# Transformer block with routed experts: four accumulation banks, mixing matrices from three engines, stores from two

**Trace summary.** The page is one execution under the profiler, slowest core; times in us unless marked ns, Lnnn a source line. Parts: engine busy times, 40 slices in busy tenths (PEclk is TensorE's granted clock), DMA queues, the critical chain, the costliest instruction groups (busy, mean ns, idle before and its releaser), DMA issues.

```text
span 2200.1 us, 36134 instructions
## 1 busy us (share of the span) xinstructions
PE 2088.3 (95%) x11458; PEld 1788.5 (81%) x11458; DVE 1441.4 (66%) x1738; ACT 1038.4 (47%) x1373; POOL 387.3 (18%) x211
## 2 busy tenths in 40 slices
PE   9998999999999899999998999999999999889996
PEld 7887788787898788788788888787888988668996
DVE  4665778876455577887646567888664576755454
ACT  3433555654344365554524445556442354753333
POOL 3543124441000013344000001344300000000000
PEclk9999999999999899999999999999999999999998
DMA  4222656542563766553266486565327567865733
GB/s 171 67 76 97 214 188 204 182 162 87 174 184 127 238 211 201 198 204 125 87 206 196 137 250 210 184 215 177 106 77 226 158 211 249 312 202 155 223 125 106
DMA packets 227861, 380.61 MB, mean 173 GB/s; under 512 B 82148, under 2 KB 147684, under 8 KB 225636
## 3 DMA queue, kind: packets, MB, share of 16 engines
q1 hardware_dynamic: 226532, 369.99, 52.3%
q0 software_dynamic: 1152, 8.39, 1.1%
HBM read 344.77 MB, written 33.55 MB: 172 GB/s over the span
## 4 chain that ended last, share of the span: by engine, by line
PE 62%; DVE 13%; issue 8%; ACT 7%; POOL 5%; DMA 3%; SPq 1%; DVEq 0%; ACTq 0%; POOLq 0%
PE banks L691 18%; PE banks L692 17%; PE banks L693 17%; DVE w_lo_t L1350 6%; POOL scratch L643 3%; ACT w_hi_t L1073 3%; PE banks L799 2%; PE banks L800 2%; DMA raw<-in_adapter_w 2%; PE banks L817 2%; DVE row_max L1402 1%; DVE scratch L1398 1%; POOL raw L633 1%; DVE row_sum L1406 1%; POOL raw L632 1%
## 5 line engine op out<-in xcount | busy, mean ns | idle before, releaser
L1350 DVE TENSOR_TENSOR w_lo_t<-raw,w_hi_t 128x1024 fp32r<-128x1024 f32 x552 | 716.7, 1320 | 77.7 <-ACT w_hi_t L1073 66.2
L1073 ACT ACTIVATE w_hi_t<-raw 128x1024 fp32r<-128x1024 f32 x552 | 568.5, 1054 | 307.8 <-PE banks L693 245.2
L691 PE MATMUL banks<-ha_hi,w_hi_t 128*128 128x512 f32 (+1 forms) x1536 | 571.0, 372 | 29.1 <-DVE ha_lo L1350 13.9
L693 PE MATMUL banks<-ha_hi,w_lo_t 128*128 128x512 f32 (+1 forms) x1536 | 560.2, 365 | 0.0
L692 PE MATMUL banks<-ha_lo,w_hi_t 128*128 128x512 f32 (+1 forms) x1536 | 560.0, 365 | 0.0
L691 PEld LDWEIGHTS banks<-ha_hi,w_hi_t 128*128 128x128 f32 x1536 | 294.4, 192 | 84.2 <-issue 26.4
L693 PEld LDWEIGHTS banks<-ha_hi,w_lo_t 128*128 128x128 f32 x1536 | 294.4, 192 | 40.8
L692 PEld LDWEIGHTS banks<-ha_lo,w_hi_t 128*128 128x128 f32 x1536 | 294.9, 192 | 37.6
L691 PE MATMUL banks<-yy,w_hi_t 128*128 (+1 forms) x768 | 263.6, 343 | 20.7 <-issue 11.5
L692 PE MATMUL banks<-yy,w_hi_t 128*128 (+1 forms) x768 | 260.0, 339 | 0.7 <-issue 0.7
L693 PE MATMUL banks<-yy,w_lo_t 128*128 (+1 forms) x768 | 259.6, 338 | 0.0
(11 more groups left out here) (144 smaller groups left out, 2719.5 us busy)
## 6 DMA issues: line engine op xcount, KB each, us to landing
raw<-in_adapter_w SPq DMA_DIRECT2D x232, 512.0 KB, 4.5
raw<-in_w SPq DMA_DIRECT2D x192, 512.0 KB, 3.5
qk_land<-in_wq SPq DMA_DIRECT2D x32, 512.0 KB, 5.4
qk_land<-in_wk SPq DMA_DIRECT2D x32, 512.0 KB, 5.9
raw<-in_wv SPq DMA_DIRECT2D x32, 512.0 KB, 4.1
raw<-in_wo SPq DMA_DIRECT2D x32, 512.0 KB, 4.7
y_dram<-yy SPq DMA_DIRECT2D x32, 512.0 KB, 6.1
yy<-y_dram SPq DMA_DIRECT2D x32, 512.0 KB, 7.1
```

Source lines behind the costliest of these rows:

```text
L691: pe.matmul(dst, l_hi, r_hi, start=start, stop=False)
L693: return pe.matmul(dst, l_lo, r_hi, start=False, stop=stop)
L1073: return act.activation(dst, src, ACT.Copy)
L1350: return dve.tensor_tensor(dst, src, hi.bitcast(F32), ALU.subtract)
```

**Timings so far.**

- median of 3 runs: 2206.18 us (2201.75 to 2208.03)
- profiled execution: 2201.76 us
- its span in the profile: 2200.1 us
- TensorE (PE) busy: 2088.3 us, 95%
- TensorE weight load (PEld) busy: 1788.5 us, 81%
- VectorE (DVE) busy: 1441.4 us, 66%
- ScalarE (ACT) busy: 1038.4 us, 47%
- GpSimd (POOL) busy: 387.3 us, 18%
- mean granted TensorE clock: 0.977 of full speed

**Task.**

```python
W = cond_weights[itok_B_0_15]                      # 64 x 64 for each sequence
h = einsum('bct,bcd->bdt', x, W)                   # "mixing" of the tokens
q, k, v = h @ Wq, h @ Wk, h @ Wv                   # 16 heads, rotary, causal softmax
x = x + attention(q, k, v) @ Wo
y = einsum('bij,bkj->bik', x, cond2_weight[itok_B_1_14])   # adapter, 1024 x 1024
gate = softmax([y, modality_ratio(y)] @ gate_w + gate_b)
top_val, top_idx = top_k(gate, 2)                  # top_val renormalised
pre = einsum('bsd,edf->ebsf', y, w1) + b1[:, None, None, :]
act = stack([tanh(pre[0]), gelu(pre[1]), silu(pre[2])])
e_out = einsum('ebsf,efd->ebsd', act, w2) + b2[:, None, None, :]
x = x + sum_i top_val[..., i] * e_out[top_idx[:, 0, i]]    # experts chosen by token 0
```

**Modification.** For the experts behind the first products of expert 0, the products use four PSUM banks (0, 1, 4, 5), and the waits for an emptied bank are loosened to fit. The second product's first two pieces of a group of four run all chunks but the last, and the last chunks of both follow. TensorE jumps from the body of the second expert straight to that of the third. ScalarE activates before it splits the next piece, and its function tables are loaded at chosen places. The mixing matrices of the first block are issued by SyncE (3), GpSimd (3) and ScalarE (2), and the first block's blending goes over four token quarters as they come; the warm-up has 8 matmuls in place of 13. The next block's tokens and mixing matrices are issued between the Wo fills, not ahead of them. The transfers that store and reload x between experts 0 and 1 are interleaved with fills. For the last four row groups of the last block ScalarE issues every other store.

```diff
-WARM = 13
+WARM = 8
+MIX_BY = {"sp": range(0, 3), "pool": range(3, 6), "act": range(6, 8)}
+HELPED = range(4, 8)
+FIRST_X = (0, 1, NP, 2, 3)
+MIX_PARTS = {1: range(0, 3), 2: range(3, 6), 4: range(6, 8)}
...
+        def expert_bank(f):
+            return GB[f % 2] if f < NC else (GB + TB)[f % RING]
+
+        def issue_mix(eng, blk, bs, landed):
+            for b in bs:
+                a = eng.value_load(idm[0:1, bass.ds(blk * BB + b, 1)], min_val=0, max_val=15)
+                h = b % 2
+                eng.dma_start(mix[h * T:h * T + T, b // 2, h * T:h * T + T], mix_w[a, :, :]).then_inc(landed, 16)
...
 # SyncE, between experts 0 and 1
-                for m in range(NC):
-                    done = shared(k, NC + m)
-                    ffn_fill(2 * NC + m)
...
+                for m in range(NC):
+                    done = shared(k, NC + m)
+                    ffn_fill(2 * NC + m, gate=lambda: save_x(m, done))
+                for f in range(3 * NC, 4 * NC):
+                    ffn_fill(f, gate=(lambda: sp.wait_ge(x_saved, saved)) if f == 3 * NC else None)
+                    for b in range((f - 3 * NC) * 2, min((f - 3 * NC) * 2 + 2, BB)):
+                        sp.dma_start(xT[:, :, bass.ds(slot[b] * T, T)], x_dram[:, :, b, :]).then_inc(x_sorted, 16)
...
 # SyncE, behind the experts
-                    with sp.If(i < NBLK - 2):
-                        sp.wait_ge(act_lo, k.act + NE * NC)
...
-                        load_x(blk, i + 3)
...
-                        fill_wo(k.pos + POS_O, range(h * RING, h * RING + 3), ids)
+                        for j in range(h * RING, h * RING + 3):
+                            fill_wo(k.pos + POS_O, (j,), ids)
+                            if j == 0:
+                                with sp.If(i < NBLK - 2):
+                                    sp.wait_ge(act_lo, k.act + NE * NC)
+                                    load_tokens(nc.s_assert_within(
...
+                            if 0 < j < 5:
+                                next_mix(MIX_PARTS[j])
...
-                        store(m, 1, m // HC)
+                        store(m, 1, m // HC, range(0, BB, 2 if m in HELPED else 1))
...
 # TensorE
-            mix_tokens(0)
+            pe.wait_ge(mixw_hi, 1)
+            pe.wait_ge(mixw_lo, 1)
+            for p in range(NP):
+                pe.wait_ge(x_hi, p + 1)
+                pe.wait_ge(x_lo, p + 1)
+                w = slice(p * P, p * P + P)
+                for c in range(len(MB)):
+                    mm = three(banks[:, MB[c], w], ha_hi[:, c, w], ha_lo[:, c, w],
+                               mix_hi[:, p, :], mix_lo[:, p, :], True, True)
...
+            mix_tokens(0, range(len(MB), NC))
...
+            def bank_free(k, f, g):
+                if f < NC:
+                    ahead = g * 2
+                elif f // NC % 2 and f % RING > 1:
+                    ahead = g * 2 - 1
+                else:
+                    ahead = g
+                pe.wait_ge(drained[f % 2], k.use[f % 2] + (k.fuse[f % 2] + f // 2 + 1 + ahead))
...
+            def expert_pair(k, f, g, base, span):
+                for s in range(2):
+                    wait_piece(k.pos + (g * RING + (k.f0 + f + s)))
+                    bank_free(k, f + s, g)
+                    chunks((f + s) % RING, expert_bank(f + s), "ha", range(NC - 1),
+                           (act_hi, act_lo, base) if s == 0 else None, span)
+                for s in range(2):
+                    chunks((f + s) % RING, expert_bank(f + s), "ha", [NC - 1],
+                           (act_hi, act_lo, base), span).then_inc(gemm_done, 1)
...
+                pieces(0, 1, 0, BB)
+                to_bodies(pe, found[0][1], names[0], marks)
+                bodies(pe, found[0][0], names[0], second, to_third)
+                bodies(pe, found[1][0], names[1], third, to_end)
+                nc.switch_bb(f"{names[1]}_end")
...
+            pe.addr_align(256, offset=0, max_nops=0)
...
 # ScalarE
-            split_x(0)
+            act.preload_act_table_set("exp_and_others")
+            act.wait_ge(mix_zeroed, 1)
+            act.wait_ge(ids_landed, 16)
+            issue_mix(act, 0, MIX_BY["act"], mix_landed)
+            split_x(0, FIRST_X)
...
+                act.preload_act_table(ACT.Silu)
                 activate(0, 0, 0)
+                act.preload_act_table_set("exp_and_others")
...
+                                activate(e, e * 2 * NC + s, g)
                                 split_ahead(e * 2 * NC + s, g)
-                                activate(e, e * 2 * NC + s, g)
                                 scaled_hi(e, s, g)
+                    if e == 1:
+                        act.preload_act_table(ACT.Gelu)
+                    else:
+                        act.preload_act_table_set("exp_and_others")
...
+                        for m in HELPED:
+                            f = (e * 2 + 1) * NC + m
+                            act.wait_ge(drained[m % 2], k.use[m % 2] + (k.fuse[m % 2] + f // 2 + 2))
+                            for b in slot:
+                                act.dma_start(out[k.i, :, m:m + 1, b * T:b * T + T],
+                                              xT[:, m:m + 1, bass.ds(slot[b] * T, T)])\
+                                    .then_inc(out_stored[m // HC], 16)
```

More of the change, by code:

```diff
@@ L268, in build @@
         const_landed = sem("const_landed")
-        ids_landed = sem("ids_landed")
+        ids_landed, mix_by_pool = sem("ids_landed"), sem("mix_by_pool")
         mix_zeroed = sem("mix_zeroed")
@@ L357, in hint_span, with to_bodies, bodies @@
             return marks
[L359 to L377, removed]
-            for n in range(BB, SPAN0 - 1, -1):
[L379 to L385, removed]
+        def to_bodies(eng, size, name, marks, prefix="", low=SPAN0, high=BB):
+            if low == high:
+                eng.br(f"{name}_body{low}").branch_hint(marks[low])
+                return
+            middle, at = (low + high + 1) // 2, prefix + name
+            eng.br_lt(size, middle, on_true=f"{at}_under{middle}", on_false=f"{at}_from{middle}")
+            with nc.body(f"{at}_from{middle}", valid_engines=[eng.engine]):
+                to_bodies(eng, size, name, marks, prefix, middle, high)
+            with nc.body(f"{at}_under{middle}", valid_engines=[eng.engine]):
+                to_bodies(eng, size, name, marks, prefix, low, middle - 1)
+        def bodies(eng, first, name, body, leave):
+            for n in range(BB, SPAN0 - 1, -1):
+                with nc.body(f"{name}_body{n}", valid_engines=[eng.engine]):
+                    leave(n, body(nc.s_assert_within(first, 0, BB - n, skip_runtime_bounds_check_because=
+                                                     "the router keeps first + size within the block"), n))
         @block.sync
@@ L419, in load_tokens, with load_mix @@
                     sp.dma_start(x_nat[:, p, :], x_pairs[blk, :, p, :]).then_inc(x_landed[h], 16)
-            def load_mix(blk, zeroed):
+            def load_mix(blk, zeroed, bs=range(BB)):
                 sp.wait_ge(mix_zeroed, zeroed)
[L424 to L432, removed]
+                issue_mix(sp, blk, bs, mix_landed)
             sp.dma_start(idm[:, :], ids_mix).then_inc(ids_landed, 16)
@@ L437, in _ @@
             sp.wait_ge(ids_landed, 16)
-            load_mix(0, 1)
+            load_mix(0, 1, MIX_BY["sp"])
             sp.dma_start(ida[:, :], ids_adapter).then_inc(const_landed, 16)
@@ L478, in _ @@
             sp.wait_ge(vt_done, NC)
-            load_x(1, 2)
+            load_tokens(1)
+            load_mix(1, 2)
             fill_wo(POS_O0, range(6, NWO), ids0)
@@ L557, in iteration, with save_x @@
                                  y_dram[:, :, b, :, :].rearrange("p c u t -> p c (u t)")).then_inc(y_sorted, 16)
-                for m in range(NC):
-                    done = shared(k, NC + m)
-                    ffn_fill(2 * NC + m)
+                def save_x(m, done):
                     sp.wait_ge(drained[m % 2], done)
@@ L573, in iteration, with store @@
                             ffn_fill(x2j * NC + f, g)
-                def store(first, n, h):
-                    for b in range(BB):
+                def store(first, n, h, bs=range(BB)):
+                    for b in bs:
                         sp.dma_start(out[i, :, first:first + n, b * T:b * T + T],
@@ L581, in iteration @@
                 if not last:
-                    with sp.If(i < NBLK - 2):
-                        sp.wait_ge(act_lo, k.act + NE * NC)
-                        blk = nc.s_assert_within(i + 2, 2, NBLK - 1, skip_runtime_bounds_check_because=
-                                                 "the branch is taken only where i + 2 is a block")
-                        load_x(blk, i + 3)
[L588 to L595, removed]
@@ L596, in iteration, with next_mix @@
-                    ids = first_ids(i + 1)
-                    for h in range(2):
```

(86 more changed lines are left out.)

**Estimate beforehand.** The prediction took TensorE as the bound, busy 2088.3 of 2200.1 us, so only its idle time could be won. Terms 16 + 8 + 4 + 4 + 8 = 40 us; it took 38 from 2206: 2168 us, 8 in 10 between 2150 and 2188.

**Effect.** The kernel now needs 2.7% less time.

The changed kernel takes 2146.97 us, the median of four executions (2140.26 to 2147.88), against 2205.16 us before: a ratio of 0.973, with a 95% interval of 0.9706 to 0.9755. That is 58 us faster, 20 us more than predicted and outside the range of 2150 to 2188 us.

The account below looks back on a forecast made before the run.

Parts of the forecast that it names:

- The jumps: TensorE's holes without a named releaser, 52.5 us: direct jumps and alignment were to take a few, 4 us.
- the strongest way to a loss: Direct jumps between bodies miss their hints: two a block at 6.6 us cost 53 us, about 2219 us; slower 0.04.
- The seam: Between blocks, TensorE's wait on the add, 9.6 us in two holes, nearly goes with transfers spread among fills: 8 us.
- Banks and pairing: Four banks and paired second products were to take two thirds of TensorE's waits of 10.9 and 13.9 us: 16 us.
- The start: Mixing matrices issued on several queues, three on the first, were to let blending start earlier: 4 us of 5.8.
- The stores: At the end, 16 of 64 stores moved to ScalarE's queue were to save 0.48 us each, 7.7 us, all on the path.

**Why the forecast was right in its direction and too small.**

**The main cause.** TensorE no longer stands still inside the later experts and behind them, and its clock stays up there. In four stretches (the third expert of each block, and the second of block 1) the time fell by 65.1 us, some of which other places gave back: 41.7 us of idle time and 23.4 us because the same matmuls ran at a mean granted clock of 1.00 in place of 0.91 to 0.94. Three parts of the change each account for a share, shown by undoing them from the changed kernel's 2147.0 us: without the prefetch hint on the jump into the third expert it took 2161.1 us; with SyncE's old order of transfers 2163.0 us; with two banks, automatic function tables and ScalarE's old order together 2159.4 us. That is 14, 16 and 12 us. The stores shared by two queues add 7.9 us and the start takes about 5 away, both read from the traces. The sum is 14 + 16 + 12 + 8 - 5 = 45 of the 58 us. Set against the kernel before as it ran beside each of the three (2203.9, 2201.5 and 2201.5 us in place of 2205.2), they come to 15, 20 and 16 us and the sum to 54. The rest, 13 or 4 us, has no run of its own. Part of it are holes that two parts each close, like one of 6.4 us in block 1's second expert, which shrank to 0.65 us even with the old queue order back; the single executions of one kernel also lie 5 to 12 us apart.

**The step that failed most: the clock was not in the sum.** The forecast said that the change can win only in the time in which TensorE stands still, and added up 40 us of it. Over the whole run the idle time fell by 36.2 us, close to that, and the busy time, which the forecast held fixed, by another 19.6 us. That the idle total came out near is partly luck, as its terms missed in both directions. The holes cost more than their length, because the clock stood at its lower level, 1.2 GHz, for a part of each of the four stretches. Not each hole did this: behind those of 2.82 and 2.29 us in block 0's third expert the clock stayed at 1.00, behind those of 2.79 to 2.96 us at the same entry of the other blocks it was 0.56 to 0.77 over the next 6 to 7 us. An estimate from the mean clocks before puts the loss in the four stretches at 0.09 x 65.8 + 0.08 x 124.8 + 0.06 x 59.0 + 0.09 x 59.3 = 24.8 us; the measured drop of busy time is 23.4 us. The Trainium skill, "TensorE: Matmul & The Clock Gate", section "Terms", takes the penalty as the time at the lower rate times the share of the clock withheld; by that rule, the trace agrees, 24.8 against 23.4 us.

**The jumps were put at 4 us and are worth 14.** The holes of 2.8 to 3.0 us at the entry of the third expert carried no releaser in the trace and were counted only in passing. In block 0 of the kernel before, whose code has no hint on the jump into that body:

```profile
687.87 0.39 PE L691 MATMUL banks<-yy,w_hi_t 128*128 x1 [2.82 <-issue]
```

Removing the hint alone from the changed kernel brought back holes of 2.2 to 3.3 us, and the last block's third expert took 50.2 in place of 46.3 us. The forecast even made a missed hint at the new jumps the strongest way to a loss; the missing hint was already a cost of the kernel before, and the hint was the gain. Its price of 6.6 us for such a jump, the longest hole of the weight load without a named releaser, was no jump at all. It is the matmuls' wait for the last split activation, seen from the weight load:

```profile
1187.71 0.29 PEld L691 LDWEIGHTS banks<-ha_hi,w_hi_t 128*128 128x128 f32 x1 [6.61 <-issue]
1187.72 0.58 PE L691 MATMUL banks<-ha_hi,w_hi_t 128*128 x1 [6.41 <-DVE ha_lo L1350]
```

**The seam was put at 8 us and is worth 16 with the rest of the queue's order.** Mixing matrices and tokens issued ahead of the Wo fills made the weights late: in block 0 of the kernel before ScalarE stood 9.87 us for a piece of Wo. VectorE, whose program has the split of that piece ahead of the add, stood 8.35 us, and the add that empties the bank TensorE needed came behind. With the old order alone put back the kernel took 2163.0 us, and TensorE waited 12.8 us for that add, against 1.7 us with the new order. The mechanism was right, and the two holes that the forecast counted went as it said, from 9.6 to 1.6 us. The term was mis-sized because only holes seen before were counted: with the rest of the change in place that wait is longer than in the kernel before, 12.8 against 9.1 us. A part is still given back: block 0's third expert ends 14.6 us earlier than before (735.6 against 750.2), block 1's second expert starts only 7.8 us earlier (1147.8 against 1155.6). At the adapter products TensorE's wait for ScalarE's split of a weight piece grew from 1.1 to 8.5 us. The chain of waits of the changed kernel between blocks 0 and 1 shows what binds there now (start us, us, what; L580 issues the stores, L1668 is VectorE's add of the Wo product):

```profile
740.28 0.40 SPq L580
740.87 2.41 DMA out<-xT
743.41 0.56 issue
743.97 5.49 DMA xT<-in_x_cols
749.58 0.70 DVE xT L1668
```

The output has to be stored before the next block's x can land in its place, and the add waits for that.

**Banks and pairing were put at 16 us, and the reason was half wrong.** The forecast laid the waits of 10.9 and 13.9 us on the banks and on the order of the products. With only the two banks and the unpaired products put back the kernel took 2144.3 us, no clear loss. What held the bank in the third expert was ScalarE: two automatic loads of a function table, 1.28 us each, with a split between them, at the head of each pass of the loop, in front of the activation that empties the bank. In block 0 of the kernel before, where TensorE then stood 2.29 us for that activation:

```profile
703.67 1.28 ACT L1073 ACT_TABLE_LOAD   x1
...
706.04 1.28 ACT L1211 ACT_TABLE_LOAD   x1
```

Hand-placed loads, the activation ahead of the split, and more banks ahead of it act on the same waits; the activation's place was not tried alone. Without the hand-placed loads alone the kernel took 2148.2 us, again no clear loss; with all three undone 2159.4 us, 12 us in place of the 16. The Trainium skill, "ScalarE activation tables: per-element evaluation and per-set limits", section "Table sets in the compiler and the runtime", says that the back end places table loads block by block of code; the trace agrees as far as it goes, with this pair inside the loop. And 6.4 of the 13.9 us were something else again: in block 1's second expert the activation stood behind the split of a weight piece that was issued behind eight reloads of x, which took the queue 8.93 us.

**The start was put at 4 us faster and became about 5 us slower.** Blending did begin 1.8 us earlier, but the shorter warm-up ended at 11.13 us, 2.9 us ahead of it. The granted clock was at 0.50 from 16.4 to 36.9 us, and the first q product started at 32.4 in place of 27.0 us. With 13 warm-up matmuls and all else of the change the clock stayed at 1.00 and that product started at 26.7 us; the kernel took 2142.8 us, a difference within the spread of the executions. Even so the spread issue of the matrices gains only 0.3 us there, not 4: that product waits for VectorE's split of the blended tokens.

**The stores were right.** 16 stores of 0.48 us moved to another queue were to save 7.7 us; from the first store to the end it is 25.3 in place of 33.2 us, 7.9 us less. No run puts the stores back, so this is read from the traces alone.

**What to carry to other kernels.**

In a kernel whose TensorE is 95% busy, list the holes of TensorE (here 2 to 6 us), count what they cost in granted clock as well as in idle time, and look for them at code that runs once a stage: a jump without a prefetch hint, a function table loaded at a loop's head, a burst of transfers ahead of the weights. Undo parts singly and together: two cures for one hole look worthless singly. Let a warm-up reach to the first real matmul: cut short of it, it put off the first q product by 5.4 us here, though the blending began 1.8 us earlier.

**What the runs showed of the hardware that was not expected.**

Behind a hole of 2.9 us at the start the granted clock was at 0.50 for 20.5 us, in which TensorE's rows show it busy throughout (20.50 us, 88 matmuls); with the hole filled the same window held 129 matmuls at 1.00. An unhinted jump cost TensorE 2.2 to 3.3 us each time, with the hint there was no gap over 0.7 us at the same place. Holes of like length were not all followed by a lower clock: behind 2.24 us at the entry of block 2's third expert it stayed at 1.00, behind 2.23 us at that of block 0 it was 0.67 over the next 5.2 us.
